# Attention stages of a fused FFN, attention, FFN kernel: gates and output tiles reordered, element work moved from VectorE to GpSimd and ScalarE

## The edit

In the V and R stage the order of chunks becomes r0, r1, v0, r2, v1, ... instead of v0, r0, v1, r1, ..., so the R chunks run ahead. ScalarE writes the tanh into SBUF, into a slot X that the K stage has finished with, and GpSimd adds one and multiplies by 1/den. The reciprocal is made by ScalarE as exp(-ln(den)). VectorE keeps ek*v and the numerator in the V chunk's PSUM bank, and one product with GpSimd's tile gives the gated chunk. A V bank thus comes free with the gated chunk instead of with ek*v, an R bank with its tanh instead of with the gate. The mixes of the next phase leave VectorE's loop over chunks; they stand between the additions of the output tiles, and four of them in the next phase's K stage. TensorE takes channels 0 to 5 of the first two output tiles, and then 6 and 7 of both. At the start, constants, weights and the first normalizations are issued in another order.

```diff
...
+def vr_fill():
+    order = ["r0", "r1"]
+    for j in range(8):
+        order.append(f"v{j}")
+        if j < 6:
+            order.append(f"r{j + 2}")
+    return order
+VR = vr_fill()
...
+    def slot_no(p, m):
+        return (mix_no(p) + m + attn_no(p)) % 3
     def xslot(p, m):
-        return X[(mix_no(p) + m) % 3][:].rearrange("p (cc t) -> p cc t", cc=8)
+        return X[slot_no(p, m)][:].rearrange("p (cc t) -> p cc t", cc=8)
+    def gate(p, j):
+        o = BLK * (j % 4)
+        return X[slot_no(p, 0)][:].bitcast(F32)[:, o:o + BLK]
+    rden = ztm[0][:].bitcast(F32)
+    def vbank(p, j):
+        return bank(fill_no(p) + 8 + VR.index(f"v{j}"))
+    def rbank(p, j):
+        return bank(fill_no(p) + 8 + VR.index(f"r{j}"))
...
+                for name in VR:
+                    j = int(name[1])
+                    out.append((vG if name[0] == "v" else aTa, 8 * ai + j + 1))
...
         def attn(p):
+            def o_pair(f, t, cc):
+                a = gj(cc)[:, 128 * t:128 * (t + 1)]
+                t_.matmul(bank(f), a, w3["wot"][:, cc, 0:512],
+                          start=cc == 0, stop=cc == 7)
+                return t_.matmul(bank(f + 1), a, w3["wot"][:, cc, 512:1024],
+                                 start=cc == 0, stop=cc == 7)
             k_stage(p, "wkt")
-            for j in range(8):
-                chunk(p, 1, "wvt", j, f0 + 2 * j).then_inc(sAv, 1)
-                if j == 0:
+            for i, name in enumerate(VR):
+                j = int(name[1])
+                if name[0] == "v":
+                    chunk(p, 1, "wvt", j, f0 + i).then_inc(sAv, 1)
+                else:
+                    chunk(p, 2, "wrt", j, f0 + i).then_inc(sAr, 1)
+                if i == 0:
                     t_.wait_ge(vE, 7 * (ai + 1))
                     if ai > 0:
-                        t_.wait_ge(vNr, 8 * ai)
+                        t_.wait_ge(vDs, 3 * ai)
                     t_.matmul(D[:], two[:], S[:, 0:BLK], start=True,
                               stop=True).then_inc(sDm, 1)
-                chunk(p, 2, "wrt", j, f0 + 2 * j + 1).then_inc(sAr, 1)
-            for t in range(4):
-                c = slice(128 * t, 128 * (t + 1))
-                token_tile(p, t, f0 + 16 + 2 * t, lambda cc: gj(cc)[:, c],
-                           "wot",
-                           (vG, 8 * ai) if t == 0 else None).then_inc(sO, 1)
+            for ccs in (range(0, 6), range(6, 8)):
+                for t in range(2):
+                    f = f0 + 16 + 2 * t
+                    if ccs[0] == 0:
+                        bank_free(f)
+                        bank_free(f + 1)
+                    for cc in ccs:
+                        weight_ready(p, "wot", cc)
+                        t_.wait_ge(vG, 8 * ai + cc + 1)
+                        last = o_pair(f, t, cc)
+                    if ccs[-1] == 7:
+                        last.then_inc(sO, 1)
+            for t in range(2, 4):
+                f = f0 + 16 + 2 * t
+                bank_free(f)
+                bank_free(f + 1)
+                for cc in range(8):
+                    last = o_pair(f, t, cc)
+                last.then_inc(sO, 1)
...
+        def late_mixes(p):
+            return p > 0 and is_attn(p - 1)
         def ffn(p):
             fi, q, nx = ffn_no(p), p + 1, p + 2
             f0 = fill_no(p) + 8
             for j in range(8):
                 v.wait_ge(aK, 8 * p + j + 1)
                 v.tensor_mul(ka(j), ka(j), ka(j)).then_inc(vKa, 1)
-                if p == 0 and j >= 4:
-                    stats(1, j - 4)
+                if p == 0 and j < 4:
+                    stats(1, j)
+                if late_mixes(p) and j < 4:
+                    mix(p, 1, 4 + j)
                 if j == 4 and from_load(q) and q > 1 and q < NPH:
                     stats(q, 3)
             for cc in range(8):
@@ -409,65 +473,73 @@
                 v.wait_ge(aK, 8 * p + j + 1)
                 if j == 1:
                     if ai > 0:
-                        v.wait_ge(vNr, 8 * ai)
+                        v.wait_ge(vNu, 8 * ai)
                     v.tensor_add(es_, ek(0), ek(1)).then_inc(vE, 1)
                 if j > 1:
                     v.wait_ge(vE, 7 * ai + j - 1)
                     v.tensor_add(es_, es_, ek(j)).then_inc(vE, 1)
                 mix(p, 2, j)
-            def gate(j):
-                v.wait_ge(vNr, 8 * ai + j + 1)
-                v.wait_ge(aTa, 8 * ai + j + 1)
-                v.scalar_tensor_tensor(gj(j), bank(f0 + 2 * j + 1), 1.0, ek(j),
-                                       ALU.add, ALU.mult).then_inc(vG, 1)
+                if late_mixes(p) and j < 4:
+                    mix(p, 1, 4 + j)
+            cb = scar[s][:, 8:9]
+            v.wait_ge(sDm, ai + 1)
+            v.tensor_copy(S[:, 0:1], cb)
+            v.tensor_tensor_scan(sy, ewb, D[:], cb, ALU.mult,
+                                 ALU.add).then_inc(vDs, 1)
+            if ai > 0:
+                v.wait_ge(gQ, 8 * ai)
+            v.tensor_scalar(rden, D[:], eu, 2e-6, ALU.mult,
+                            ALU.max).then_inc(vDs, 1)
+            v.wait_ge(vDs, 3 * ai + 2)
+            v.tensor_copy(cb, S[:, BLK:BLK + 1])
+            v.tensor_add(rden, rden, sx).then_inc(vDs, 1)
+            def gated(j):
+                v.wait_ge(gQ, 8 * ai + j + 1)
+                v.wait_ge(vNu, 8 * ai + j + 1)
+                v.tensor_mul(gj(j), vbank(p, j), gate(p, j)).then_inc(vG, 1)
+            def ekv(j):
+                v.wait_ge(sAv, 8 * ai + j + 1)
+                v.tensor_mul(vbank(p, j), ek(j), vbank(p, j)).then_inc(vEv, 1)
+            ekv(0)
             for j in range(8):
-                v.wait_ge(sAv, 8 * ai + j + 1)
-                if j == 0:
-                    v.wait_ge(vE, 7 * ai + 7)
-                v.tensor_mul(ek(j), ek(j), bank(f0 + 2 * j)).then_inc(vEv, 1)
-                if j == 0:
-                    cb = scar[s][:, 8:9]
-                    v.wait_ge(sDm, ai + 1)
-                    v.tensor_copy(S[:, 0:1], cb)
-                    v.tensor_tensor_scan(sy, ewb, D[:], cb, ALU.mult,
-                                         ALU.add).then_inc(vDs, 1)
-                    mix(q, 0, j)
-                    v.wait_ge(vDs, 4 * ai + 1)
-                    v.tensor_scalar(D[:], D[:], eu, 2e-6, ALU.mult,
-                                    ALU.max).then_inc(vDs, 1)
-                    v.tensor_copy(cb, S[:, BLK:BLK + 1])
-                    v.wait_ge(vDs, 4 * ai + 2)
-                    v.tensor_add(D[:], D[:], sx).then_inc(vDs, 1)
-                    v.wait_ge(vDs, 4 * ai + 3)
-                    v.reciprocal(D[:], D[:]).then_inc(vDs, 1)
-                    v.wait_ge(vDs, 4 * ai + 4)
+                n = vbank(p, j)
+                if j > 0:
+                    v.wait_ge(vNu, 8 * ai + j)
                 else:
-                    mix(q, 0, j)
-                    v.wait_ge(vNu, 8 * ai + j)
+                    v.wait_ge(vDs, 3 * ai + 3)
                 cj = scar[s][:, j:j + 1]
                 v.tensor_copy(S[:, 0:1], cj)
+                if j > 0:
+                    gated(j - 1)
                 v.wait_ge(vEv, 8 * ai + j + 1)
-                v.tensor_tensor_scan(sy, ewb, ek(j), cj, ALU.mult,
+                v.tensor_tensor_scan(sy, ewb, n, cj, ALU.mult,
                                      ALU.add).then_inc(vSc, 1)
-                if j > 0:
-                    gate(j - 1)
+                if j < 7:
+                    ekv(j + 1)
                 v.wait_ge(vSc, 8 * ai + j + 1)
                 v.tensor_copy(cj, S[:, BLK:BLK + 1])
-                v.scalar_tensor_tensor(ek(j), ek(j), eu, sx, ALU.mult,
+                v.scalar_tensor_tensor(n, n, eu, sx, ALU.mult,
                                        ALU.add).then_inc(vNu, 1)
-                v.wait_ge(vNu, 8 * ai + j + 1)
-                v.tensor_mul(ek(j), ek(j), D[:]).then_inc(vNr, 1)
-            gate(7)
+            gated(7)
+            mix(q, 0, 0)
+            mix(q, 0, 1)
             for t in range(4):
-                mix(q, 1, 2 * t)
                 v.wait_ge(sO, 4 * ai + t + 1)
                 v.tensor_add(rtile(p, t), rtile(p, t),
                              banks(f0 + 16 + 2 * t)).then_inc(vR, 1)
-                mix(q, 1, 2 * t + 1)
-                stats(nx, t)
+                if t < 3:
+                    mix(q, 0, 2 * t + 2)
+                    mix(q, 0, 2 * t + 3)
+                if t > 0:
+                    stats(nx, t - 1)
+            stats(nx, 3)
+            for cc in range(4):
+                mix(q, 1, cc)
...
+            if t == 0 and p >= 2 and is_attn(p - 2):
+                s_.wait_ge(gQ, 8 * attn_no(p - 2) + 8)
...
             for j in range(8):
-                mu_z(q, 0, j)
                 s_.wait_ge(sAr, 8 * ai + j + 1)
-                r = bank(f0 + 9 + 2 * j)
-                s_.activation(r, r, AF.Tanh, scale=0.5).then_inc(aTa, 1)
+                if j >= 4:
+                    s_.wait_ge(vG, 8 * ai + j - 3)
```

(109 more changed lines are left out.)

## The program it belongs to

```python
def ffn(z):
    r = sigmoid(mix(z, mu_r) @ W_r.T)
    k = square(relu(mix(z, mu_k) @ W_k.T))
    return r * (k @ W_v.T)

def attn(z):
    k, v = mix(z, mix_k) @ Wk.T, mix(z, mix_v) @ Wv.T
    r = sigmoid(mix(z, mix_r) @ Wr.T)
    for t in tokens:                      # per head, d channels
        eu  = exp(u + k[t]); ek = exp(k[t])
        num = sa + eu * v[t]
        den = sb + max(sum(eu), 1e-6)     # one sum for a head
        sa, sb = ew * sa + ek * v[t], ew * sb + sum(ek)
        out[t] = num / den
    return (r * out) @ Wo.T

x = x + 0.5 * ffn(LN(x));  x = x + attn(LN(x));  x = x + 0.5 * ffn(LN(x))
```

## Baseline

| what | value |
|---|---|
| time, median of 3 runs | 1356.36 us (1354.86 to 1356.55) |
| profiled execution: its time, its span | 1354.22 us, 1352.7 us |
| TensorE matmuls busy | 1209.8 us, 89% |
| VectorE (DVE) busy | 1007.5 us, 74% |
| ScalarE (ACT) busy | 695.5 us, 51% |
| GpSimd (POOL) busy | 143.2 us, 11% |
| chain that ended last, by engine | PE 61%, DVE 19%, issue 9%, ACT 5% |
| DVE for one chunk: scan L453, numerator L459, 1/den product L462, ek*v L429, gate L422 | 1278, 743, 687, 682, 670 ns |
| DVE reciprocal L445, one for each attention phase | 3367 ns |

### Its profile

How to read it: one execution, slowest core, us unless ns; L and a number is a source line. 1 busy time by engine, 2 the same in 40 slices (tenths; PEclk the granted TensorE clock), 3 DMA queues, 4 the chain that set the end, 5 groups by cost and what they waited for, 6 DMA issues and landing times.

```text
span 1352.7 us, 19264 instructions; the slowest of 8 cores (1343.0 to 1352.7 us)
## 1 busy us (share of the span) xinstructions
PE 1209.8 (89%) x5904; PEld 551.6 (41%) x5904; DVE 1007.5 (74%) x1579; ACT 695.5 (51%) x1012; POOL 143.2 (11%) x348
## 2 busy tenths in 40 slices
PE   1899878799999988889999997988999998796998
PEld 1344334244444433334444442433444444342443
DVE  2667898966666799895667689897666678989653
ACT  4756536365576634437655763524666565363531
POOL 5520000011010101000110100101001100010100
PEclk9999999899999998989999998998999999898999
DMA  7993000003200000001230000000212000000011
GB/s 142 195 166 61 1 1 1 1 1 125 94 32 0 2 1 1 0 1 47 79 126 1 1 1 1 1 0 1 94 71 87 0 1 1 1 1 1 1 63 63
DMA packets 17811, 49.59 MB, mean 37 GB/s; under 512 B 2224, under 2 KB 2352, under 8 KB 17712
## 3 DMA queue, kind: packets, MB, share of 16 engines
q0 software_dynamic: 8064, 14.68, 7.2%
q1 hardware_dynamic: 9216, 33.56, 7.1%
q10 hardware_dynamic: 432, 0.12, 0.0%
HBM read 46.26 MB, written 16.78 MB: 47 GB/s over the span
## 4 chain that ended last, share of the span: by engine, by line
PE 61%; DVE 19%; issue 9%; ACT 5%; DMA 3%; POOL 2%; DVEq 1%; ACTq 0%; POOLq 0%
PE G L277 20%; PE G L279 20%; PE G L262 19%; DVE S L453 6%; DVE E L459 3%; DVE E L429 3%; PE Tp L244 3%; DMA fwvt_s<-fwvt 3%; DVE D L445 2%; ACT ztm L503 2%; ACT X L533 1%; ACT E L557 1%; DVE E L422 1%; DMA two_s<-two 1%; DVE small L458 1%
## 5 line engine op out<-in xcount | busy, mean ns | idle before, releaser
L367 DVE SCALAR_TENSOR_TENSOR X<-zfm,small,X 128x512 bf16<-128x512 bf16 x448 | 323.7, 745 | 49.1 <-ACT X L533 48.7
L533 ACT ACTIVATE X<-zfm,sml_s 128x512 bf16<-128x512 bf16 x448 | 293.1, 711 | 0.0
L262 PE MATMUL G<-X,fwkt_s 128*128 128x512 bf16 x1024 | 234.5, 382 | 3.6 <-DVE X L367 3.0
L503 ACT ACTIVATE ztm<-R,small 128x1024 bf16<-128x1024 f32 x96 | 118.7, 1237 | 161.1 <-POOL small L645 161.1
L277 PE MATMUL G<-fwvt_s,E 128*128 128x512 bf16 x512 | 195.1, 381 | 1.0 <-DMA fwvt_s<-fwvt 1.0
L279 PE MATMUL G<-fwvt_s,E 128*128 128x512 bf16 x512 | 194.9, 381 | 0.0
L279 PE MATMUL G<-fwrt_s,X 128*128 128x512 bf16 x512 | 194.1, 379 | 0.0
L277 PE MATMUL G<-fwrt_s,X 128*128 128x512 bf16 x512 | 194.0, 379 | 0.0
L262 PE MATMUL G<-X,wrt_s 128*128 128x512 bf16 x512 | 131.4, 403 | 48.4 <-DVE E L422 48.4
L386 DVE SCALAR_TENSOR_TENSOR E<-E,G 128x1024 f32<-128x1024 f32 x64 | 78.1, 1220 | 101.6 <-PE G L279 101.4
L262 PEld LDWEIGHTS G<-X,fwkt_s 128*128 128x128 bf16 x1024 | 98.8, 98 | 118.1 <-issue 9.0
(11 more groups left out here) (55 smaller groups left out, 1267.1 us busy)
## 6 DMA issues: line engine op xcount, KB each, us to landing
R<-x SPq DMA_DIRECT2D x32, 512.0 KB, 3.6
out<-R SPq DMA_DIRECT2D x32, 512.0 KB, 2.7
fwkt_s<-fwkt POOLq DMA_DIRECT2D x8, 256.0 KB, 5.6
fwrt_s<-fwrt POOLq DMA_DIRECT2D x8, 256.0 KB, 20.6
fwvt_s<-fwvt POOLq DMA_DIRECT2D x8, 256.0 KB, 30.4
wkt_s<-wkt POOLq DMA_DIRECT2D x8, 256.0 KB, 15.9
wvt_s<-wvt POOLq DMA_DIRECT2D x8, 256.0 KB, 24.6
wrt_s<-wrt POOLq DMA_DIRECT2D x8, 256.0 KB, 33.3
```

Source lines behind the costliest of these rows:

```text
L262: last = t_.matmul(bank(f), w3[name][:, j, 128 * cc:128 * (cc + 1)], x[:, cc, :], start=cc == 0, stop=cc == 7)
L367: v.scalar_tensor_tensor(x, z3[seq_of(p)][:, cc, 0:BLK], omu_ap(p, m, cc), x, ALU.mult, ALU.add).then_inc(vX, 1)
L503: s_.activation(ztm[n % 2][:], rtile(p, t), AF.Identity, bias=rn[n % 4][:, 1:2], scale=rn[n % 4][:, 0:1]).then_inc(aN, 1)
L533: s_.activation(xslot(p, m)[:, cc, :], z3[seq_of(p)][:, cc, 1:BLK + 1], AF.Identity, scale=mu_ap(p, m, cc)).then_inc(aM, 1)
```

## Timing with the edit

New time over old: 0.948, so faster.

The changed kernel takes 1285.52 us (median of 4 runs, 1285.02 to 1285.80) against 1356.36 us; the ratio is 0.948, with a 95% interval of 0.9462 to 0.9499. It is 70.8 us faster; 74 us were forecast. All times here are medians of runs in the faster of the program's two states; in the slower one the cores of a die show a lower granted TensorE clock.

The account below looks back on a forecast made before the run. The prediction took VectorE to bound attention's V and R stage before the change and TensorE after it; 118 - 36 - 8 = 74 us gained, so 1356 - 74 = 1282 us, range 1262 to 1310 us.

Parts of the forecast that it names:

- TensorE would set the pace: V and R stage of attention: TensorE replaces VectorE as limit, about 28.7 us instead of 43.4, at most 118 us in eight.
- The first R chunk waits for its last mix: Second of two attention phases: VectorE and ScalarE enter the K stage late; 9 us lost, four times, 36 us.
- The hand-overs: At each of eight hand-overs, the first K chunk waits for its mixes: 1 us allowed each.
- The start: Start of the kernel, reordered: left at no change in time.
- GpSimd as the limit: V and R loop: GpSimd's two operations take 5.5 us a chunk, not 4.61; about 1430 us; chance of slower 0.05.

## Looking back

### Why the prediction was right, and where two of its terms were not

- **The main cause.** The kernel became 70.8 us faster because VectorE's turn over one chunk of attention fell from 4.61 to 3.46 us, and the 3.38 us of reciprocal ahead of it went to ScalarE. The V and R stage and the O stage took 44.22 instead of 58.74 us in a typical phase, 111 us less in all eight, of which the K stages behind them gave back 47 us. With the product with 1/den alone put back on VectorE its turn was 4.10 us and the kernel took 1319.4 us, 33.9 us more; with the reciprocal alone put back it took 1292.1 us, 6.6 us more. The mixes, the other part that left the turn, were not put back alone: their share is argued from the length of the turn and not shown by a run.

- **"TensorE would set the pace", a gain of 14.7 us a phase.** The size was right: 14.52 us were measured, and the V and R stage is 28.53 us, where 28.7 us were forecast. In part this was luck. The 43.4 us from which the forecast set out reach 4.2 us into the O stage; the V and R stage took 39.38 us and gained 10.85. The other 3.67 us came from the O stage, which the forecast left as it was: its waits for gated chunks fell from 37.5 to 14.5 us in the whole run, and its granted clock rose from 0.82 to 1.00. The words were half right. TensorE's two chunks need 3.45 us and VectorE's turn, forecast at 3.35, takes 3.46 us with nothing idle in it, so both are full. That is why TensorE shows no wait within the stage, but 1.72 us for the last gated chunk behind it, and why a turn longer by 0.64 us cost 33.9 us, most of the 41 us that 64 such turns add up to.

- **What the forecast left out.** It gave no time to the order of chunks and output tiles. With the V chunks first again the kernel took 1314.3 us, 28.8 us more. Of these some 13 us lie in the K stages, with a wait for the mixes that this edit added, and some 15 us in the V and R and O stages: a gate that goes through ScalarE and GpSimd comes late, and VectorE waited 3.68 us for the first one. With the first two output tiles one after the other it took 1298.3 us, 12.8 us more. These prices do not add up to the gain: each is what one part is worth with the rest of the change in place.

- **"The first R chunk waits for its last mix", 9 us in the second attention phase.** This step failed, though its size was near. The K stage there grew by 7.17 us in a typical phase, 27 us in four where 36 were forecast, but TensorE waited for ScalarE (4.07 us for the copy out of the transposes' bank), and then ran at a lower granted clock (0.86 over the stage). Four scalings of 2.54 us stood in ScalarE's list behind two normalizations that waited for fresh statistics. With the four moved ahead, the kernel took 1260.0 us, 25.6 us less, and the clock was 1.00. Only then did the first R chunk wait for a mix, 0.89 us. The late mixes are real, but they were the second limit, hidden behind the first. The prediction named ScalarE's lateness beside VectorE's, but took the wait from the wrong one.

- **The hand-overs, 8 us in all.** Mis-sized: the wait for the first K chunk's mixes is 0.29 us, but the FFN's K stage behind attention grew from 15.42 to 20.36 us by the same late copy (2.85 us of waiting, then a lower clock). That is 20 us in four phases.

- **The start, no change.** Phase 1 is reached 3.6 us earlier. The sum held because the terms' errors cancel: 118 - 36 - 8 = 74 us forecast, 111 - 27 - 20 + 4 = 68 us by the stages of the two profiled executions, whose spans differ by 68.6 us.

- **GpSimd as the limit.** The rival forecast, about 1430 us, needed 5.5 us for a chunk on GpSimd; its two operations take 1.49 and 1.27 us, less than VectorE's turn, and with the R chunks ahead VectorE never waits for it. The Trainium skill, "GPSIMD Engine Reference", section "Engine selection", says that operations with two inputs are about twice as slow there as on VectorE and that those with one input run roughly at line rate. The trace agrees on the first (1269 ns beside VectorE's 691 ns for its product of 512 columns) and not on the second (1491 ns for adding a constant, beside 726 ns for VectorE's operation on one tensor of this size).

- **ScalarE's reciprocal.** Ln and Exp cost a phase two table loads of 1.28 us, one ahead of Ln and one ahead of the next tanh; they are off the path: GpSimd has the first gate done at 464.5 us, and VectorE, busy with the first chunks, takes it at 466.1 without a wait. The Trainium skill, "ScalarE: Activation LUTs", section "Table sets: the hidden batching unit", says that ln and then exp need one load since one set has both. The trace agrees: there is none between Ln and Exp. The Trainium skill, "ScalarE: Activation LUTs", section "What ACT_TABLE_LOAD costs", puts every switch of sets at 1283 ns for the load and about 1380 ns for a drain. The trace agrees on the load (1283 ns) and shows no such drain: Exp, the second load and the tanh behind it follow one another within 0.02 us.

### What to carry to other kernels

Where two engines run one loop in step, price the longer turn and then look at how far the second engine is behind: after this change the turns are 3.45 and 3.46 us, so neither has room, and a turn 0.64 us longer cost 33.9 us. Take the bounds of a stage from the timeline of the engine that it is named by: here a window that reached 4.2 us into the next stage showed the gain of two stages as that of one. When work is moved out of a loop, follow every engine's list in order through the hand-over to the next stage: an instruction that waits for fresh results holds back all that is listed behind it, and here moving four scalings ahead of two normalizations gave back 25.6 us. The delay of an operand that passes through several engines can be hidden by making its inputs earlier, as here with the R chunks.

### What the runs showed of the hardware

- On GpSimd a 128x512 float32 operation with one input took longer (1491 ns) than one with two (1269 ns). On VectorE the two-input product took 691 ns.
- The lower granted clock behind a wait of TensorE is a cost of its own: 16 matmuls behind the 4.07 us of waiting took 5.71 us instead of 3.62, and with the wait cut to 1.63 us they took 3.62 us. So the wait of 4.07 us cost about 6 us in all, an estimate from these lengths.
- VectorE's in-place work in PSUM cost no more than in SBUF here: ek*v took 680 ns with its result in PSUM (682 ns before), the scan 1273 ns (1278 before), the numerator 750 ns (743 before).
